# A vision tower with wavelet tokens, attention and routed experts: the wavelet gates, the attention halves and the hand-over to the MLP reordered

**Trace summary.** How to read it: one execution, slowest core, us unless ns; L and a number is a source line. 1 busy time by engine, 2 the same in 40 slices (tenths; PEclk the granted TensorE clock), 3 DMA queues, 4 the chain that set the end, 5 groups by cost and what they waited for, 6 DMA issues and landing times.

```text
span 823.0 us, 15022 instructions
## 1 busy us (share of the span) xinstructions
PE 727.1 (88%) x4631; PEld 636.6 (77%) x4632; DVE 328.9 (40%) x1003; ACT 296.8 (36%) x759; POOL 286.9 (35%) x323
## 2 busy tenths in 40 slices
PE   1976999999987899999999974899999999999994
PEld 1855788888875678777888664798989989999983
DVE  6373464655524224444334345232332333233320
ACT  0421455555532244543445231333332333333331
POOL 6002555656644124434442322121222222222212
PEclk9876697989967999999999876999999999999998
DMA  9404999100000691011000135212121221122110
GB/s 233 152 10 94 306 305 305 36 0 1 1 1 2 242 373 37 28 40 40 26 28 24 40 130 188 40 33 39 24 37 34 32 35 33 28 32 39 33 25 1
DMA packets 53307, 63.92 MB, mean 78 GB/s; under 512 B 6140, under 2 KB 48952, under 8 KB 53096
## 3 DMA queue, kind: packets, MB, share of 16 engines
q1 hardware_dynamic: 43944, 54.15, 22.2%
q0 software_dynamic: 7872, 8.65, 6.2%
q10 hardware_dynamic: 1456, 0.68, 0.4%
HBM read 31.01 MB, written 31.38 MB: 76 GB/s over the span
## 4 chain that ended last, share of the span: by engine, by line
PE 70%; DVE 9%; issue 5%; ACT 4%; DMA 4%; SPq 3%; POOL 3%; DVEq 1%; POOLq 0%; ACTq 0%
PE bank L1462 66%; SPq L511 3%; DMA arena<-in_L_tok_Wa 2%; POOL small L477 1%; DVE small L461 1%; POOL arena L654 1%; DMA dense<-routed_rows 1%; ACT arena L1322 1%; DMA h<-arena 1%; ACT dense L1438 1%; DVE arena L951 1%; PE bank L1872 1%; PE bank L1491 1%; PE bank L1749 1%; DVE arena L469 1%
## 5 line engine op out<-in xcount | busy, mean ns | idle before, releaser
L1462 PE MATMUL bank<-arena,dense 128*128 128x256 f32 (+3 forms) x1472 | 322.0, 390 | 17.4 <-ACT dense L1438 6.0
L1462 PEld LDWEIGHTS bank<-arena,dense 128*128 128x128 f32 (+1 forms) x1472 | 258.9, 196 | 64.1 <-issue 22.4
L1438 ACT ACTIVATE dense<-bank,small 128x128 f32<-128x128 f32 x320 | 91.6, 370 | 196.8 <-PE bank L1462 196.8
L740 POOL DMA_INDIRECT out_tokens<-dense,slot_ids x40 | 77.6, 1939 | 237.9 <-DVE dense L1227 211.8
L1462 PEld LDWEIGHTS bank<-dense 128*128 128x128 f32 x1280 | 150.6, 193 | 2.0
L1462 PE MATMUL bank<-dense 128*128 128x128 f32 x1280 | 150.7, 276 | 0.0
L1462 PE MATMUL bank<-dense,arena 128*128 128x256 f32 (+2 forms) x656 | 112.5, 381 | 1.7 <-ACT arena L1306 0.7
L654 POOL TENSOR_TENSOR arena<-arena 128x512 f32<-128x512 f32 x64 | 80.2, 1278 | 68.9 <-ACT arena L1322 68.9
L1462 PEld LDWEIGHTS bank<-dense,arena 128*128 128x128 f32 (+2 forms) x656 | 86.7, 212 | 19.7 <-issue 5.1
L1462 PE MATMUL bank<-arena 128*128 128x34 f32 (+6 forms) x740 | 87.4, 306 | 6.5 <-POOL arena L654 5.3
L1462 PEld LDWEIGHTS bank<-arena 128*128 128x128 f32 (+3 forms) x740 | 82.4, 192 | 13.3 <-issue 9.0
(11 more groups left out here) (204 smaller groups left out, 547.5 us busy)
## 6 DMA issues: line engine op xcount, KB each, us to landing
routed_rows<-x SPq DMA_DIRECT2D x8, 2385.0 KB, 23.6
arena<-in_L_ffn_w SPq DMA_DIRECT2D x16, 1024.0 KB, 12.0
dense<-routed_rows SPq DMA_DIRECT2D x40, 132.5 KB, 2.1
arena<-in_x SPq DMA_DIRECT2D x4, 512.0 KB, 7.1
arena<-in_L_attn_w SPq DMA_DIRECT2D x2, 1024.0 KB
h<-arena SPq DMA_DIRECT2D x16, 128.0 KB
out_tokens<-h SPq DMA_DIRECT2D x8, 256.0 KB, 2.1
dense<-in_L_ffn_rw SPq DMA_DIRECT2D x1, 1024.0 KB, 9.1
```

The costliest lines, as they stand in the source:

```text
L740: pool.indirect_dma_start(out=sums[:, :], out_offset=bass.IndirectOffsetOnAxis(ap=slot_ids[par][:, 0:1], axis=0), in_=y[par], in_offset=No ...
L1438: act.activation(hT[par][:, k, :], psUP[par][c][:, P * m:P * m + P], ACT.Silu, bias=b1now[par][:, k:k + 1]).then_inc(hT_sb, 1)
L1462: return pe.matmul(out, lhsT, rhs, start=start, stop=stop, **kw)
```

**Starting point.**

| what | before |
|---|---|
| median of 3 runs | 827.07 us (825.01 to 843.43) |
| the profiled execution | 824.74 us, span 823.0 us |
| TensorE (PE) busy | 727.1 us, 88% |
| VectorE (DVE) busy | 328.9 us, 40% |
| ScalarE (ACT) busy | 296.8 us, 36% |
| GpSimd (POOL) busy | 286.9 us, 35% |
| chain that ended last | PE 70%, DVE 9%, issue 5%, ACT 4%, DMA 4%, SyncE's queue 3%, POOL 3% |

**Computes.**

```python
    for _ in range(LEVEL):
        cur, h, v, d = _dwt2(cur)
        details.append((h, v, d))
    aw = jax.nn.sigmoid(cur.reshape(B, -1) @ Wa + ba)
    rec = cur * aw[:, :, None]
    for (h, v, d), (Wd, bd) in zip(reversed(details), det_params):
        flat = jnp.stack([h, v, d], axis=1).reshape(B, -1)
        w = jax.nn.softmax(flat @ Wd + bd, axis=-1)
        rec = _idwt2(rec, h * w[:, 0, None, None], v * w[:, 1, None, None], d * w[:, 2, None, None])
...
    h = concat([cls_tok, rec]);  x = layernorm(h)
    q, k, v = split(x @ w_qkv.T)                       # 16 heads of 16
    q_f, k_f = elu(q @ proj) + 1, elu(k @ proj) + 1    # 64 features
    kv = k_f.T @ v;  attn = (q_f @ kv) / (q_f @ sum(k_f))
    x = layernorm(x + attn @ w_out.T + b_out)
    x = layernorm(x + gelu(x @ w1.T + b1) @ w2.T + b2)
    h = h + x
    x = layernorm(h);  logits = silu(x @ rw1 + rb1) @ rw2 + rb2;  top 2 of 8 experts
    out = h + sum over the two: prob * (silu(x @ w1[e] + b1[e]) @ w2[e] + b2[e])
```

**Change tried.** The dots of levels 3 and 2 come first and have a gate chain of their own, those of level 1 a second one; in the dots the weights, padded to 64 columns, are now the stationary side and the bands the moving one. Of the relaying, three transfers go to GpSimd's queue, and the wait for all images is moved behind the first key-value sums. The copies for the class query come after the last wavelet level, its other work after the first token statistics. Both output halves of image g are attended in step g + 1, the turn and the projection after the key-value sums. The class query attends once, with eight products placed in 32-row groups of two banks. The first MLP group is interleaved with the end of the last image's attention. The diff is cut to its core.

```diff
+        def attended(g, j):
+
+            return psL[1] if j and isinstance(g, int) and g >= B - 2 else psX
+
+        def relay(eng, b, j, done):
+
+            p0 = STRIPS * b + STRIPS // T * j
+            eng.dma_start(h[:, T * b + j, :], img[p0:p0 + STRIPS // T, :].rearrange("p (r n) -> p r n", r=ROWS)
+                          ).then_inc(done, 16)
...
             sp.wait_ge(image_ready, 1)
             for b in range(B):
-                for j in range(T):
-                    p0 = STRIPS * b + STRIPS // T * j
-                    sp.dma_start(h[:, T * b + j, :],
-                                 img[p0:p0 + STRIPS // T, :].rearrange("p (r n) -> p r n", r=ROWS)
-                                 ).then_inc(relaid[min(b, 3)], 16)
+                relay(sp, b, 0, relaid[min(b, 4)])
+                if b >= HELPED:
+                    relay(sp, b, 1, relaid[min(b, 4)])
             sp.wait_ge(pad_ready, 1)
...
-            dve.wait_ge(dots_ps, 1)
-            link(dve.tensor_tensor(dotted, psDots.rearrange("p (l s) -> p l s", s=STRIPS),
-                                   own.rearrange("p (o s) -> p o s", o=1).to_broadcast([P, 10, STRIPS]), ALU.mult))
-            dve.tensor_reduce(dots, dotted, AX_X, ALU.add).then_inc(dots_ready, 1)
...
+            def pick(i):
+
+                dve.wait_ge(dots_ps, i + 1)
+                link(dve.tensor_tensor(dotted, psDots[i].rearrange("p (b s) -> p b s", s=STRIPS),
+                                       own.rearrange("p (o s) -> p o s", o=1).to_broadcast([P, B, STRIPS]), ALU.mult))
+                link(dve.tensor_reduce(dots, dotted, AX_X, ALU.add))
+                dve.tensor_copy(dotted, dots.rearrange("p (b o) -> p b o", o=1).to_broadcast([P, B, STRIPS])
+                                ).then_inc(dots_ready, 1)
+
+            def logits_of(i, spans, levels):
+
+                dve.wait_ge(totals_ready, i + 1)
+                for c0, c1, scale in spans:
+                    ins = dve.scalar_tensor_tensor(out=gate[:, 8 * i + c0:8 * i + c1], in0=psTotal[i][:, c0:c1],
+                                                   scalar=scale, in1=bd[:, 8 * i + c0:8 * i + c1], op0=ALU.mult,
+                                                   op1=ALU.add)
...
+                gh, gv, gd = (gate[:, c0 + k:c0 + k + 1] for k in range(3))
                 link(dve.tensor_scalar(dd[:, 2 * q:3 * q], dd[:, 2 * q:3 * q], gd, None, ALU.mult))
-                for r, g, op in ((0, gh, ALU.add), (1, ngh, ALU.add)):
+                for r, g in ((0, gh), (1, ngh)):
                     dve.scalar_tensor_tensor(out=lo4[:, :, r, :], in0=band(dd[:, 0:q]), scalar=g,
-                                             in1=band(app[lvl]), op0=ALU.mult, op1=op)
+                                             in1=band(app[lvl]), op0=ALU.mult, op1=ALU.add)
                 for r, op in ((0, ALU.add), (1, ALU.subtract)):
                     ins = dve.scalar_tensor_tensor(out=hi4[:, :, r, :], in0=band(dd[:, q:2 * q]), scalar=gv,
                                                    in1=band(dd[:, 2 * q:3 * q]), op0=ALU.mult, op1=op)
                 link(ins)
...
+            def merge(lvl):
+
+                q = app[lvl].shape[1]
                 to = img if lvl == 1 else app[lvl - 1]
                 o2 = to[:, 0:4 * q].rearrange("p (m two) -> p m two", two=2)
                 dve.tensor_tensor(o2[:, :, 0], lohi[:, 0:2 * q], lohi[:, 2 * q:4 * q], ALU.add)
-                ins = dve.tensor_tensor(o2[:, :, 1], lohi[:, 0:2 * q], lohi[:, 2 * q:4 * q], ALU.subtract)
-                if lvl == 1:
-                    ins.then_inc(image_ready, 1)
-                else:
-                    link(ins)
...
-
-            dve.wait_ge(c_ps, 3)
-            for i in range(2):
-                dve.tensor_scalar(c_kl[0:1, 512 * i:512 * i + 512], psAT[i][0:1, :], 0.0, None, ALU.max)
-                dve.tensor_scalar(c_kf[0:1, 512 * i:512 * i + 512], psAT[i][0:1, :], 0.0, None, ALU.min)
-            dve.tensor_scalar(c_ql, psL[1][:, 0:PAIRS], 0.0, None, ALU.max)
-            dve.tensor_scalar(c_qf, psL[1][:, 0:PAIRS], 0.0, None, ALU.min).then_inc(c_done, 1)
...
+                return dve.tensor_tensor(o2[:, :, 1], lohi[:, 0:2 * q], lohi[:, 2 * q:4 * q], ALU.subtract)
+
+            pick(0)
+            logits_of(0, ((0, 3, 0.25), (4, 8, 0.125)), 2)
+            coarse = gate[:, 0:8].rearrange("p (l k) -> p l k", k=4)
+            dve.wait_ge(exps_ready, 1)
+            dve.tensor_scalar(gsc[:, 2:3], gate[:, 7:8], 1.0, None, ALU.add)
+            link(dve.tensor_reduce(gsc[:, 3:5], coarse[:, :, 0:3], AX_X, ALU.add))
+            link(dve.reciprocal(gsc[:, 6:9], gsc[:, 2:5]))
+
...
+            dve.tensor_scalar(gsc[:, 12:14], coarse[:, :, 0], -1.0, None, ALU.mult)
+            link(dve.tensor_scalar(app[3][:, :], app[3][:, :], gate[:, 7:8], None, ALU.mult))
+            spread(3, 4, gsc[:, 13:14])
+            link(merge(3))
+            pick(1)
+            spread(2, 0, gsc[:, 12:13])
+            logits_of(1, ((0, 3, 0.5),), 1)
+            link(merge(2))
+            dve.wait_ge(c_ps, 1)
+            dve.tensor_copy(c_xT, psT[:, 0:KD]).then_inc(c_done, 1)
+            dve.wait_ge(exps_ready, 2)
+            link(dve.tensor_reduce(gsc[:, 15:16], gate[:, 8:11], AX_X, ALU.add))
+            link(dve.reciprocal(gsc[:, 16:17], gsc[:, 15:16]))
+            link(dve.tensor_scalar(gate[:, 8:11], gate[:, 8:11], gsc[:, 16:17], 1.0 / 4, ALU.mult, ALU.mult))
+            link(dve.tensor_scalar(gsc[:, 17:18], gate[:, 8:9], -1.0, None, ALU.mult))
+            spread(1, 8, gsc[:, 17:18])
+            merge(1).then_inc(image_ready, 1)
+
+
+            dve.wait_ge(c_ps, 2)
+            dve.tensor_copy(c_qT, psT[:, 4:4 + KD])
+            dve.memset(c_va[0:1, :, HD:VA], 1.0)
+            dve.tensor_copy(c_va[0:1, :, 0:HD], psL[0][0:1, 0:D].rearrange("p (h d) -> p h d", h=HEADS))
+            dve.tensor_copy(c_kT, psT[:, 6:6 + KD]).then_inc(c_done, 1)
             dve.tensor_tensor(cx[0:B, 1, :], cx[0:B, 1, :], bout_bc[0:B, :], ALU.add)
             dve.wait_ge(image_ready, 1)
-            dve.wait_ge(relaid[0], 16 * T)
+            dve.wait_ge(relaid[0], 16)
+            dve.wait_ge(helped[0], 16)
...
-                if peeled and g == 0:
-                    dve.wait_ge(relaid[3], 16 * T * (B - 3))
                 for i in range(4):
                     negatives(i)
                 if not peeled or g >= 1:
-                    attention_rows(g - 1, 1 - par, 1)
+                    attention_rows(g - 1, 1 - par, 0)
                 if not peeled or g + 2 < B:
                     norm_tokens(g + 2, par)
+                if not peeled or g >= 1:
+                    attention_rows(g - 1, 1 - par, 1)
+                if peeled and g == 0:
+                    dve.wait_ge(relaid[3], 16 * T)
                 if not peeled or g + 3 < B:
                     token_stats(g + 3, 1 - par)
+                if peeled and g == B - 1:
+                    dve.wait_ge(x1_ready, 1)
+                    moments(dve, link, x1_of(0), P, T, x_var)
+                if peeled and g == 0:
+                    dve.wait_ge(c_ps, 4)
+                    dve.tensor_copy(c_kv[:, :, :], psX[:, 0:PAIRS * PW].rearrange("p (m n) -> p m n", m=PAIRS)
+                                    ).then_inc(c_done, 1)
+                    dve.wait_ge(c_done, 5)
                 for i in range(4, 8):
                     negatives(i)
-                if not peeled or g >= 1:
-                    x1_rows(g - 1, 1 - par)
                 dve.wait_ge(kv_ps, g + 1)
                 kvv = psX[:, 0:PAIRS * PW].rearrange("p (m n) -> p m n", m=PAIRS)
...
                 ins.then_inc(kvbd_ready, 1)
                 if not peeled or g + 1 < B:
                     v_rows(g + 1, 1 - par)
-                attention_rows(g, par, 0)
+                if peeled and g == 0:
+                    dve.wait_ge(relaid[4], 16 * T * (B - 4))
+                    link(dve.memset(c_qw[:, :, :], 0.0))
+                    dve.tensor_copy(c_qw[:, :, 0], c_qf).then_inc(c_done, 1)
+                if peeled and g == B - 1:
+                    norm_x1(0, 0, True)
+                if not peeled or g >= 1:
+                    x1_rows(g - 1, 1 - par)
             attention_step(0, 0)
...
+            attention_rows(B - 1, 1, 0)
             attention_rows(B - 1, 1, 1)
-            class_rows(0)
+            dve.wait_ge(x1_ready, 2)
+            norm_x1(1, 1)
             dve.wait_ge(pads_stored, 16 * E)
             dve.wait_ge(idle_stored, 16)
             x1_rows(B - 1, 1)
+            class_rows()
             dve.wait_ge(x1_ready, B)
...
+                    at_ = first + i
+                    c, j = at_ // per_band, at_ % per_band
+                    slot = 3 if c == 3 else 3 * j + c
+                    if lvl == 1:
+                        p0, start, stop = 64 * (at_ % 2), at_ < 2, at_ >= 22
...
                     else:
-                        w = wdT[lvl][0:n, 3 * BANDS * j:3 * BANDS * (j + 1)]
```

(193 more changed lines are left out.)

239 lines of the change are left out of this document (107 added, 132 removed).

**Forecast.** The prediction took TensorE to bind most of the kernel, with only its gaps and half-clock stretches to win back: 827 - 10 (start) - 2 (attention loop) - 8 (hand-over) = 807, with some clock 805 us, range 795 to 818.

**Effect.** The kernel now needs 5.0% less time.

The changed kernel took 785.69 us (median of 10 runs, 782.37 to 789.48), the kernel before 830.36 us (10 runs, 822.03 to 843.43). The ratio is 0.9499, with a 95% interval of 0.9463 to 0.9535. It leaves out four slow runs of the kernel before, more than 1.5% above its fastest; the other six have a median of 827.4 us. The profiled execution took 782.04 us.

What follows compares the result with a forecast made beforehand.

Steps and rivals of the forecast that it cites:

- the direction: Whole kernel: faster by over 2% at chance 0.70, within 2% at 0.25, slower at 0.05.
- the sum: Whole kernel: 827 - 10 - 2 - 8 = 807 us, from gains at start, attention loop and routing hand-over.
- some granted clock comes with denser work: Whole kernel: a higher granted TensorE clock from denser work takes the forecast from 807 to 805 us.
- The attention loop: Attention steps: gaps are small; later attends and att transposes give minus 2 us over all steps.
- The image ready at about 52 us: Start: levels 3 and 2 finished beside the fine dots, class copies moved behind; image at about 52, not 57.2.
- The start as a whole: Start: earlier first tokens and no wait for all images in the first step, minus 10 us.
- The first tokens: Start: first normalized tokens at about 60 instead of 68.01, by splitting three images over two queues and moving class work.
- The dots: Wavelet dots at the start: streaming 128 columns instead of 48 costs about plus 1 us.
- The hand-over: Attention to routing: earlier first MLP group and one class stage return two thirds of idle and clock loss, minus 8 us.
- Its clock term: Hand-over to routing: 5 us of clock loss, counted with some 7 us idle, two thirds of it to be won back.
- Routing and experts keep their time: Routing and experts, after attention: their 500 us stay unchanged.
- The way to slower: Attention steps: later attends meet ScalarE and GpSimd, 4 us wait in each of eight steps, 839 us; slower at 0.05.

**Why the prediction was wrong: the direction held, every gain of the sum was put too small.**

**The main cause of the measured outcome.** The change takes away most of TensorE's waits in the first steps, in the attention loop and at the hand-over to routing. In the step of image 0 and in the loop the matmuls behind the waits also go from half clock (1.2 GHz) to full (2.4 GHz). Of 42.7 us between the two profiled executions, 18.8 us is idle time of TensorE and 23.9 us its busy time, for practically the same number of matmuls. The mechanism was tested in the loop: a wait of 1.3 to 1.4 us put into each of the four loop steps of the changed kernel took the step from 17.7 to 20.7 us, its granted clock from 1.00 to 0.92, the four steps together from 72.1 to 82.8 us, and the whole kernel from 785.9 to 801.1 us. The Trainium skill says in "TensorE: Matmul & The Clock Gate", "What's actually happening", that "the default state is throttled, and activity releases the throttle"; these steps agree, but not every one does: after the change the step of image 1 stands at 0.83 although TensorE is busy in all of its 20.52 us.

**The step that failed: busy time was taken as fixed.** Outside the hand-over the prediction priced idle time alone and gave 2 us to the clock ("some granted clock comes with denser work"). Against these 2 us, TensorE's busy time fell by 10.8 us between the first turned tokens and the first features of image 1 (2.2 us of it is one attend that moved out of this stretch) and by 4.0 us over the steps of images 1 to 6.

**The attention loop was put at minus 2 us** because its idle times are small (19.22 of 20 us busy). But the busy time was itself stretched: the step of image 3 took 20.9 us at a clock of 0.91, and eight records behind its last wait, of 1.56 us for GpSimd, took 3.56 us and 1.97 us further on. After, such a step takes 17.70 us at 1.00. The steps of images 2 to 4 gained 9.1 us, those of images 1, 5 and 6 gave 1.8 back: 7.3 us in all, and 8.4 with the attention order alone put into the old kernel. That kernel as a whole gained only 4.5 us (interval of the ratio 0.9896 to 0.9992): it gave 3.2 us back at the end of attention, where one attend more now waits.

**The image ready at about 52 us was right:** 52.8, before 57.2. The move of the class copies carries it: with them alone put back ahead of the last level, it was ready at 60.3 and the kernel took 8.0 us more.

**The start as a whole was put at minus 10 us and brought 17.6**, the largest miss (first features of image 1 at 88.67 instead of 106.26). The first tokens came at 62.92, not at 60: the first transfer took 6.65 us to land. What was missed lies behind them: the step of image 0 ran at a clock of 0.68 for 21.3 us and now runs at 1.00 for 13.9. The step of image 1 behind it did not gain (20.36 us at 0.94, now 20.52 at 0.83). With the old relaying and its wait for all images alone put back, the step of image 0 began 6.25 us later and ended 11.9 us later, at a clock of 0.56, and the kernel took 11.4 us more.

**The dots, put at about plus 1 us, became cheaper.** The sum had compared the streamed columns, 128 against 48. Per group of eight records the dots fell from 0.99 to 0.66 us, and the weight loads in front of them, of 64 columns instead of 128, from 195 to 136 ns. The Trainium skill says of weight loads in "TensorE: Matmul & The Clock Gate", "LDWEIGHTS (loading the stationary operand)", that their columns count and not their partitions; the direction agrees. The gain of this part was not measured by itself.

**The hand-over was put at minus 8 us, two thirds of 7 us idle and 5 us of clock, and brought 13.2.** From the features of image 7 to the first router turn TensorE was idle 12.1 us before and 1.5 after; the prediction had read only 240 to 280 us and its 7 us of idle time, leaving out waits of 1.5 and 1.4 us before 240 and of 1.75 us behind 280. Its clock term was wrong here: the clock was 0.82 and is 0.80, and the busy time fell by only 2.6 us (53.3 to 50.7). And the trace shows a different source for it, the class query's products: two stages of eight records, before, and one of sixteen in 32-row groups, after.

```profile
244.83 3.79 PE L1462 MATMUL bank<-arena,small 128*1 128x272 f32 x8
...
253.94 1.99 PE L1462 MATMUL bank<-arena,small 128*1 128x272 f32 x8
```

```profile
233.23 1.12 PE L1538 MATMUL bank<-arena 128*32 128x272 f32 x16
```

They fell from 5.8 to 1.1 us, while one attend more (1.9 to 3.8 us) came into this stretch. With the first MLP group alone moved behind the attention again, the kernel took 6.1 us more; in the trace this part was 4.5 us longer, all of it idle time. The one class stage in place of two was not run by itself.

**Routing and experts keep their time: right.** 534.4 us before; 529.7 in the profiled execution after, and 533.0 to 534.8 in four more executions of the same code.

**The way to slower, a new wait of 4 us in each step, did not come:** the longest wait of TensorE in a loop step after is 0.21 us.

**What stays open.** The class copies, the relaying and the place of the MLP group, put back one at a time, cost 8.0, 11.4 and 6.1 us, the loop's order some 8 in the trace; that is 34 of about 42 us, and they need not add up. The dots with a narrower weight side, the one class stage and the part of the runs of before with slow dots were not measured alone. Why the clock falls in some steps without a wait is open too.

**What to carry to other kernels.**

Read a wait of TensorE together with the granted clock of the stretch behind it: where the same group of matmuls takes 1.97 us in one place and 3.56 us in another, removing the wait in front of it can be worth more than its length (2.2 times in the loop here). It need not be: at the hand-over the clock stayed at 0.80 to 0.82 with and without the waits, and only their own length counted. A busy share above 90% says nothing against such a gain, since half-clock matmuls count as busy; compare the mean time of one form across stages. And when a stage is reordered, price the stage up to its next fixed event, with every wait in it, not the two slices that look worst.

**What the hardware showed that was not expected.**

- The clock need not fall at the gap: in the kernel with the added waits TensorE waited until 133.72, ran at full speed for over 10 us (8 records in 1.97 us), and the turn at 144.58 then took 1.09 us instead of 0.63. In the kernel before, at 164.00, the slow matmuls came straight behind the wait.
- A step without a wait of over 0.21 us can have a lower clock too: of the changed kernel's steps, that of image 1 took 20.52 us at 0.83 and that of image 5 19.01 us at 0.91, both with 0.00 us idle. Every execution of the new order without the added waits had one or two steps of 19.0 to 20.7 us among those of images 1 to 6, with no wait of over 0.31 us in them.
- Filled DMA queues do not lower it: steps of 17.70 us ran at 1.00 beside a DMA share of 1.12.
- Placed in 32-row groups of two banks, sixteen records of the class query's products took 1.12 us, where eight of them one after the other took 1.99, both at a granted clock of 1.00.
- With the old dots, the same instructions took 0.99 us a group in one execution and 1.78 in another; the weight loads took 195 and 333 ns. The first tokens moved by 8.9 us. The profile gives a granted clock of 1.00 in both, but it gives 1.00 from the launch on, also up to 18 us, where TensorE runs nothing. The turns between the dots slowed alike, from 0.62 to 1.08 us for four records, and such a group takes 1.12 us at half clock later in the trace; so half clock that the profile does not show may be behind it. That is not shown. In all five profiled executions with the new dots a group took 0.66 us. The weight loads of the dots in the list of groups by form (instructions, busy us, mean ns, idle before), in the kernel before, in the one with the attention order alone, and in the changed kernel:

```profile
L1462 PEld LDWEIGHTS bank<-arena 128*128 128x128 f32 x60 | 7.4, 195 | 0.0
```

```profile
L1464 PEld LDWEIGHTS bank<-arena 128*128 128x128 f32 x60 | 13.7, 333 | 0.0
```

```profile
L1538 PEld LDWEIGHTS bank<-arena 128*64 128x64 f32 x60 | 3.8, 136 | 1.2 <-issue 0.8 <-ACT arena L1335 0.3
```
